# Backward edge part of a two-layer graph network: ten steps deep, pair layout, spilled row statistics, gate and count off TensorE, equal sources merged within 256 edges

### Which function is being tuned?

```python
# layer 0, h = relu(layernorm(x))
k = h @ Wk; q = h @ Wq; v = edge_attr_128 @ Wv                      # 8 heads of 16
e = exp(logits - max over edges of dst); att = e / (sum over dst + 1e-16)
he = segment_sum(v * att, dst)
beta = sigmoid(concat([he, h, he - h]) @ W_beta)
he = beta * h + (1 - beta) * he
x = x + layernorm(relu(layernorm(he, g, b) @ W_ff1) @ W_ff2 + he)
# layer 1, h = relu(layernorm(x)), ssp(v) = softplus(v) - log(2)
W = (ssp(edge_attr_32 @ w_f1 + b_f1) @ w_f2 + b_f2) * edge_weight[:, None]
agg = segment_sum((h @ w_in + b_in)[dst] * W, src)
x = x + ssp(agg @ w_o1 + b_o1) @ w_o2 + b_o2
```

### What does the change do?

Nothing of the result's definition changes. In the forward part the spilled rows take their mean and reciprocal deviation along; the constant sum of GpSimd (`d_base`) moves from lag 2 to lag 3, behind the gathers, with two buffers instead of four. All index columns are loaded at once at the start, the tables of store rows (`put_dram`) and add rows (`row_dram`) are computed once and stored at the end of the forward part. In the backward part the row statistics are read, not computed; two rows lie interleaved so that one statistics instruction covers 256 columns; the gate's dot products are one multiplication on GpSimd, one on VectorE and one sum over 256 columns; softplus's last sum and the result with its base row move to VectorE; the filter's scaling by edge weight moves to ScalarE; the input bias is a product on TensorE. Equal sources are matched within 256 edges, not 512, and the earlier ones are counted by mask and sum on VectorE. The indirect adds wait for each other in pairs, with two stores between pairs, and in the last part pairs of adds and of gathers alternate. The backward lags reach 10, in rounds of eight ticks, and many tiles have more buffers.

```diff
+    XW = 2 * T * D + 4 * T
+    XD = XW - T * D
+    xd_dram = nc.dram_tensor("xd_dram", [EG * P, XD], F32, kind="Internal").ap()
     q_dram = nc.dram_tensor("q_dram", [P, EG * R], F32, kind="Internal").ap()
+    put_dram = nc.dram_tensor("put_dram", [EG * P, T], I32, kind="Internal").ap()
+    row_dram = nc.dram_tensor("row_dram", [EG * P, 2 * T], F32, kind="Internal").ap()
     lead_dram = nc.dram_tensor("lead_dram", [EG * P, T], I32, kind="Internal").ap()
...
+        all_idx = sb("all_idx", [P, 3, EG, T], I32)
+        all_more = sb("all_more", [P, EG, T])
+        all_put = sb("all_put", [P, EG, T], I32)
+        all_rows = sb("all_rows", [P, EG, 2, T])
...
+                for i, index in enumerate((src_col, dst_col, next_col)):
+                    sp.dma_start(all_idx[:, i], index.rearrange("(g p) t -> p g t", p=P)).then_inc(idx_all, 16)
...
-                    held(sp, sp_passed, f_got[a.slot(U)], a.landed(0, 2 * T))
-                    sp.dma_start(spill(xd_dram, at_p), f_x[:, a.slot(2), T:]).then_inc(f_xd_out[a.slot(U)], 16)
+                    held(sp, sp_passed, f_xn_done, a.done())
+                    sp.dma_start(col_of(xd_dram, at_p), f_xs[:, a.slot(2), T * D:]).then_inc(f_xd_out[a.slot(U)], 16)
...
+                sp.wait_ge(put_all, 3)
+                sp.dma_start(put_dram.rearrange("(g p) t -> p g t", p=P), all_put[:]).then_inc(tables_out, 16)
+                sp.dma_start(row_dram.rearrange("(g p) (a t) -> p g a t", p=P, a=2), all_rows[:]).then_inc(tables_out, 16)
+                sp.wait_ge(tables_out, 32)
...
-                walk(pool, GROUPS, [(EACH, 2, d_base), (SPARSE, 1, f_gathers((0, 1, 2, 3))), (SPARSE, 2, f_gathers((4, 5, 6, 7))),
-                                    (EACH, 0, d_products)], (1, 5), ROUND)
+                walk(pool, GROUPS, [(SPARSE, 1, f_gathers((0, 1, 2, 3))), (SPARSE, 2, f_gathers((4, 5, 6, 7))),
+                                    (EACH, 3, d_base), (EACH, 0, d_products)], (1, 5), ROUND)
...
+                dve.tensor_tensor(all_more[:], all_idx[:, 1], all_idx[:, 2], ALU.is_equal)
+                dve.tensor_copy(all_rows[:, :, 0], all_idx[:, 0]).then_inc(put_all, 1)
+                dve.wait_ge(put_all, 1)
+                dve.scalar_tensor_tensor(all_put[:], all_more[:], float(N + 1), all_idx[:, 1], ALU.mult, ALU.add).then_inc(put_all, 1)
+                dve.tensor_tensor(all_rows[:, :, 1], trash[:].rearrange("p (g t) -> p g t", g=1).to_broadcast([P, EG, T]),
+                                  all_rows[:, :, 0], ALU.subtract).then_inc(put_all, 1)
...
-                def b_before(a):
-                    s = a.slot(2)
-                    held(pool, pool_passed, b_eq_done, a.done())
-                    held(pool, pool_passed, b_tot_done, a.done(2))
-                    for j in range(T):
-                        last = pool.tensor_tensor(b_tri[:, s, j], b_eq[:, s, j * R + j * P:j * R + (j + 1) * P], upper[:], ALU.mult)
-                    last.then_inc(b_tri_done, 1)
...
-                walk(pool, EG, [(EACH, 2, b_result), (EACH, 2, b_filters), (EACH, 4, b_add), (EACH, 2, b_store),
-                                (EACH, 2, b_before)], (1, T))
...
+                def b_add(j):
+                    def step(a):
+                        k = a.slot(U)
+                        if j == 0:
+                            held(pool, pool_passed, b_idx_done, a.done())
+                            held(pool, pool_passed, b_totc_done, a.done())
+                            held(pool, pool_passed, b_added[2], a.landed(1))
+                            held(pool, pool_passed, b_added[3], a.landed(1))
+                        elif j == 2:
+                            held(pool, pool_passed, b_added[0], a.landed())
+                            held(pool, pool_passed, b_added[1], a.landed())
+                        added(pool, agg, b_agg_idx[:, k, j:j + 1], b_tot[:, k, j], AGG_ROWS - 1, True, b_added[j])
+                    return step
+                def b_products(a):
+                    s = a.slot(2)
+                    held(pool, pool_passed, b_u_done, a.done())
+                    held(pool, pool_passed, b_arg_done, a.done(2))
+                    pool.tensor_tensor(half_of(b_prod[:, s], 0), b_u[:, a.slot(U)], wb_h_b, ALU.mult).then_inc(b_uprod_done, 1)
+                walk(pool, EG, [(EACH, 1, b_products)] +
+                     [(SOLO, 10, b_add(0)), (SOLO, 10, b_add(1)), (EACH, 7, b_store(0)), (EACH, 7, b_store(1)),
+                      (SOLO, 10, b_add(2)), (SOLO, 10, b_add(3)), (EACH, 7, b_store(2)), (EACH, 7, b_store(3))], (1, 6, T), ROUND)
...
+                walk(pool, EG, [(SOLO, 3, c_store(0)), (SOLO, 3, c_store(1)), (OCTO, 0, c_gather(0)), (OCTO, 0, c_gather(1)),
+                                (SOLO, 3, c_store(2)), (SOLO, 3, c_store(3)), (OCTO, 0, c_gather(2)), (OCTO, 0, c_gather(3))],
+                     (1, 2, T), ROUND)
...
-                def b_stats(a):
-                    b_xst.on_vector(dve, a, b_x[:, a.slot(U)])
                 def b_dots(a):
+                    s = a.slot(2)
+                    dve.wait_ge(b_he_done, a.done())
+                    dve.tensor_tensor(half_of(b_prod[:, s], 1), tiles(B_HE), wb_he_b, ALU.mult).then_inc(b_prod_done, 1)
+                    dve.wait_ge(b_prod_done, a.done())
+                    dve.wait_ge(b_uprod_done, a.done())
+                    after(dve, b_ex_done, a.done(2))
+                    dve.reduce_sum(b_arg[:, s], b_prod[:, s].rearrange("p (j h) d -> p j (h d)", h=2), axis=mybir.AxisListType.X)\
+                       .then_inc(b_arg_done, 1)
...
+                        last = dve.scalar_tensor_tensor(one_of(b_w[:, s], j), b_u[:, a.slot(U), j], b_beta[:, s, j:j + 1], b_a[:, s, j],
                                                         ALU.mult, ALU.add)
                     last.then_inc(b_w_done, 1)
                     dve.wait_ge(b_w_done, a.done())
-                    b_wst.on_vector(dve, a, b_w[:, s])
+                    for q in range(NP):
+                        last = dve.bn_stats(b_wbn[:, s, q * 6:(q + 1) * 6], b_w[:, s, q * 2 * D:(q + 1) * 2 * D])
+                    last.then_inc(b_wbn_done, 1)
...
                 def b_residual(a):
                     s = a.slot(2)
                     dve.wait_ge(b_o_done, a.done())
-                    after(dve, b_yn_done, a.done(1))
-                    dve.tensor_tensor(b_y[:], b_w[:, s], tiles(B_O), ALU.add).then_inc(b_y_done, 1)
+                    dve.wait_ge(b_rstdw_done, a.done())
+                    after(dve, b_x1_done, a.done(1))
+                    for j in range(T):
+                        last = dve.scalar_tensor_tensor(one_of(b_y, j), b_un[:, s, j], b_root[:, a.slot(U), j:j + 1], tiles(B_O)[:, j],
+                                                        ALU.mult, ALU.add)
+                    last.then_inc(b_y_done, 1)
                     dve.wait_ge(b_y_done, a.done())
-                    b_yst.on_vector(dve, a, b_y)
+                    after(dve, b_lny_done, a.done(2))
+                    for q in range(NP):
+                        last = dve.bn_stats(b_ybn[:, s, q * 6:(q + 1) * 6], b_y[:, q * 2 * D:(q + 1) * 2 * D])
+                    last.then_inc(b_ybn_done, 1)
+                def b_result(a):
+                    s, k = a.slot(2), a.slot(U)
+                    rows = rows_of(b_xs[:, a.slot(DEEP)])
+                    dve.wait_ge(b_rstdy_done, a.done())
+                    after(dve, b_u1_done, a.done(2))
+                    for j in range(T):
+                        last = dve.scalar_tensor_tensor(one_of(b_x1[:, s], j), one_of(b_y, j), b_rstdy[:, s, j:j + 1], rows[:, j],
+                                                        ALU.mult, ALU.add)
+                    last.then_inc(b_x1_done, 1)
+                    dve.wait_ge(b_x1_done, a.done())
+                    for q in range(NP):
+                        last = dve.bn_stats(b_zbn[:, s, q * 6:(q + 1) * 6], b_x1[:, s, q * 2 * D:(q + 1) * 2 * D])
+                    last.then_inc(b_zbn_done, 1)
+                def b_base(a):
+                    s, k = a.slot(2), a.slot(U)
+                    after(dve, b_put[k], a.landed(U, T))
+                    dve.tensor_tensor(b_out[:, k].rearrange("p (q t d) -> p q t d", q=NP, t=2),
+                                      b_x1[:, s].rearrange("p (q d t) -> p q t d", q=NP, t=2), c_b_two, ALU.add).then_inc(b_out_done, 1)
+                def b_softplus(a):
+                    dve.wait_ge(b_ln_done, a.done())
+                    after(dve, b_w2_done, a.done(1))
+                    dve.scalar_tensor_tensor(b_ssp[0:FF, :], bank[0:FF, B_F], 0.0, b_ln[:], ALU.max, ALU.add).then_inc(b_ssp_done, 1)
                 def b_sources(a):
...
+                    s, k, d = a.slot(2), a.slot(U), a.slot(DEEP)
+                    count = b_tot[:, k, :, FF]
+                    dve.wait_ge(b_loaded2[k], a.landed(0, 6))
                     after(dve, b_tot_done, a.done(2))
...
```

(122 more changed lines are left out.)

454 lines of the change are left out of this document (214 added, 240 removed).

### What does the profiler show before the change?

How to read it: one execution, slowest core, us unless ns; L and a number is a source line. 1 busy time by engine, 2 the same in 40 slices (tenths; PEclk the granted TensorE clock), 3 DMA queues, 4 the chain that set the end, 5 groups by cost and what they waited for, 6 DMA issues and landing times. The chain is left out here.

```text
span 4136.9 us, 50773 instructions
## 1 busy us (share of the span) xinstructions
PE 2864.7 (69%) x11374; PEld 1952.1 (47%) x11374; DVE 3007.1 (73%) x9721; ACT 1854.6 (45%) x4708; POOL 2140.1 (52%) x1733
## 2 busy tenths in 40 slices
PE   5677776676777667777774888888888886444443
PEld 3444444444444444444442767667667665222221
DVE  6999998988989899998985888777777772111111
ACT  4454444544444454454443555555555552222222
POOL 5444343334334344344320566666666666888887
PEclk9888888888878888887885666665665665555555
DMA  6522222222222222222212233333223321333333
GB/s 238 186 89 77 80 80 79 75 79 73 81 79 79 75 80 73 81 79 73 81 50 65 59 60 59 59 67 60 59 58 58 58 48 17 31 31 31 32 31 29
DMA packets 232545, 289.52 MB, mean 70 GB/s; under 512 B 119233, under 2 KB 145656, under 8 KB 229158
## 3 DMA queue, kind: packets, MB, share of 16 engines
q1 hardware_dynamic: 147078, 198.64, 15.8%
q0 software_dynamic: 81536, 62.76, 10.8%
q10 hardware_dynamic: 3744, 26.36, 1.6%
HBM read 153.61 MB, written 135.74 MB: 70 GB/s over the span
## 5 line engine op out<-in xcount | busy, mean ns | idle before, releaser
L551 POOL TENSOR_TENSOR room<-room,wb_row 128x1024 f32<-128x1024 f32 x98 | 195.0, 1990 | 1176.1 <-DVE room L684 1176.1
L953 PE MATMUL bank<-w_c,room 128*128 128x128 f32 x3136 | 547.3, 348 | 167.7 <-DVE room L733 167.7
L953 PEld LDWEIGHTS bank<-w_c,room 128*128 128x128 f32 x3136 | 525.8, 261 | 178.6 <-issue 178.6
L940 PE MATMUL bank<-room,w_g 128*128 128x512 f32 x784 | 464.3, 721 | 44.7 <-ACT room L850 44.4
L451 POOL DMA_INDIRECT room<-in_x_dram,room x392 | 410.3, 1047 | 104.2 <-issue 96.4
L858 ACT ACTIVATE room<-bank,z_bias 128x512 f32<-128x512 f32 x392 | 245.8, 677 | 428.5 <-PE bank L940 428.3
L928 PE MATMUL bank<-ident,room 128*128 128x128 f32 x784 | 155.1, 331 | 328.9 <-ACT room L842 328.9
L1511 PE MATMUL bank<-room 128*128 128x64 f32 (+1 forms) x1568 | 352.9, 399 | 0.0
L1145 POOL DMA_INDIRECT out_dram<-room x196 | 307.8, 1570 | 66.6 <-issue 58.6
L1123 POOL DMA_INDIRECT agg<-room x196 | 310.8, 1586 | 60.6 <-issue 54.7
L928 PEld LDWEIGHTS bank<-ident,room 128*128 128x128 f32 x784 | 103.6, 165 | 477.2 <-ACT room L842 388.2
(11 more groups left out here) (192 smaller groups left out, 6581.5 us busy)
## 6 DMA issues: line engine op xcount, KB each, us to landing
room<-in_x_pairs_dram SPq DMA_DIRECT2D x98, 512.0 KB, 4.8
out_dram<-room SPq DMA_DIRECT2D x98, 512.0 KB, 3.1
agg<-zeros ACTq DMA_DIRECT2D x25, 1024.0 KB, 6.4
room<-in_dst_row_dram SPq DMA_DIRECT2D x49, 256.5 KB, 4.1
room<-in_attrT_dram SPq DMA_DIRECT2D x49, 256.0 KB
xd_dram<-room SPq DMA_DIRECT2D x49, 256.0 KB, 3.0
q_dram<-room SPq DMA_DIRECT2D x49, 256.0 KB, 3.0
room<-q_dram SPq DMA_DIRECT2D x49, 256.0 KB, 2.8
```

The lines of the kernel that those rows point to most:

```text
L940: last = pe.matmul(bank[:, D_Z + h], w1_g[:, h * P:(h + 1) * P], d_unT[:, e], start=True, stop=True)
L953: last = pe.matmul(tiles(D_O)[:, j], d_rz[:, e * H2 + h, j * P:(j + 1) * P], w2_c[:, h], start=(h == 0), stop=(h == H2 - 1))
```

### What were the times without the change?

| what | value |
| --- | --- |
| median of 3 runs | 4136.14 us (4132.23 to 4136.61) |
| the profiled execution | 4138.58 us, its span 4136.9 us |
| TensorE (PE) busy | 2864.7 us (69%), x11374 |
| VectorE (DVE) busy | 3007.1 us (73%), x9721 |
| ScalarE (ACT) busy | 1854.6 us (45%), x4708 |
| GpSimd (POOL) busy | 2140.1 us (52%), x1733 |
| indirect add to `agg` (L1123) | 310.8 us, x196, 1586 ns each |
| indirect add to `out` (L1145) | 307.8 us, x196, 1570 ns each |
| mean granted TensorE clock | 0.709 |

### Faster or slower?

Change in run time: +3.6%.

The changed kernel takes 4285.31 us (median of 4 runs, 4281.34 to 4298.25) against 4136.38 us: a ratio of 1.0365, 95% interval 1.034 to 1.039. It is slower by 149 us, where 161 us less had been forecast. Its profiled span is 4279.6 us.

A forecast was written before the change was run, and what follows sets the result against it. VectorE was taken to bound the backward step at 21 us instead of 25: 196 us saved over 49 steps, less about 20 for filling and draining and 15 for tables, 4136 - 161, about 3975 us, range 3880 to 4065 us.

The forecast's parts named there:

- the sentence that left the forward part as it was: Forward part: the prediction left its time as it was, so it added nothing to the sum.
- The step of 21 us that was forecast for the backward part: Backward part: a step falls from 25 us to 21 us, with VectorE 90% busy as the limit.
- 196 saved less 20 given back: Backward part: 49 steps at 4 us each save 196 us; longer filling and draining give back about 20 us.
- 15 had been forecast: Backward part, TensorE's work a step: 21.6 us, less 7 us, plus 0.5 for the bias product, about 15 us.
- 18.9 us forecast: Backward part, VectorE's work a step: loses about 15 us, gains nearly as much in wide operations, sum 18.9 us.
- The strongest opposite case: Backward part: deeper in-order schedules wait on one another, wide operations cost double; step 26 us, kernel 4220 us; slower: chance 0.04.
- wide operations at twice the price: Backward part, within the opposite case: VectorE's wide equality and mask operations run at twice their price of 1.20 us.
- Filling, draining and tables: Longer filling and draining give back about 20 us; loading and storing the index tables whole costs about 15 us.
- The last part: Last part of the kernel: its GpSimd order stays full, so its time was left as it was.

### Why was the prediction wrong?

**The main cause of the measured slowdown** is the forward part, which lost 92 of the 143 us of difference between the profiled spans. GpSimd's constant sum had followed its products and run mostly beside VectorE's statistics; behind the gathers it meets VectorE operations with two SBUF inputs and holds them: a comparison of 0.67 us takes 3.03 us. Putting the sum behind the products in the changed kernel gave back 60 us (4285.31 to 4225.37); making only that change of order in the kernel before cost 229 us (4363.69). Of the 92 us 33 stay lost with the sum behind the products, and their cause is open. The step of the prediction that failed here is the sentence that left the forward part as it was. The moved line was in the diff, and VectorE was 90% busy there, so anything that held it had to show.

The Trainium skill, page "SBUF — State Buffer", section "SBUF: two separate sides", says that VectorE operations in a 2-port performance mode or with two SBUF inputs, the latter only against GpSimd operations that read SBUF, share one port pair with GpSimd under an exclusive lock: whichever starts first has it for its whole instruction, and the other blocks. The trace agrees on who is held: two-input operations wait (3.03 us for 0.67), while statistics with one input keep their time beside GpSimd (410 to 414 ns before and after). It differs on the order: by the records the comparison started 0.36 us ahead of the sum and was held all the same. By that rule the new place of the sum was a rival, with an estimated price of up to 2.4 us, the duration of the sum, per tick.

**The step of 21 us that was forecast for the backward part** failed, and it is the largest part of the miss. From -161 us forecast to +143 us measured between the spans are 304 us: 166 are the backward part (196 saved less 20 given back were forecast, 10 were gained), 92 the forward part, 24 the start and the passage between the parts, 22 the last part. The step stayed at 25.0 us. Two sizes in it were off. TensorE's work of 21.6 us a step fell to 18.2 where 15 had been forecast, about half as far, at nearly the same granted clock (0.62): its remaining products took longer than before, the feed-forward's second ones 431 ns instead of 358, the input products 387 instead of 292, the filter's first 1059 instead of 776. VectorE's was overestimated (18.9 us forecast, 391.81 us over 24 steps or 16.3 measured).

Neither of the two sets the pace. The error is that the busiest engine was taken to set it once the lags are deep. Two rings set it, closed chains of waits within a tick that come back to their own start: one through ScalarE and TensorE, 25.2 us long in the trace, one through VectorE, ScalarE and TensorE, which is nearly as long. Opening one left the time at 4241 us (VectorE's shifts a tick later) or raised it to 4310 us (filter product ahead); opening both gave 4019 us and a step of 19.2 us, which is below the 21 us that were forecast, and VectorE was 85% busy. That 4019 us lies in the forecast range is in part chance, as a shorter step than forecast and a forward part longer than forecast offset each other. The strongest opposite case, in-order schedules that wait on one another, named the mechanism of the backward part, but with a chance of 4 in 100; its second half, wide operations at twice the price, did not occur (1.22 us).

**Filling, draining and tables** were put at 35 us together. The start costs 14.5 us more: three index loads in 16-byte pieces stand ahead of the first rows in the queue and hold it for 0.6, 3.8 and 8.4 us. Between forward and backward part the table stores cost about 20 us: from VectorE's last operation to the first load are 23.8 us, and in the kernel before 3.6. The issues of the changed kernel:

```profile
2318.14 0.69 DVE L694 TENSOR_TENSOR room<-room,bank 128x512 f32<-128x512 f32 x1
2319.23 0.43 SPq L519 DMA_DIRECT2D put_dram<-all_put  x1
2319.71 10.21 SPq L520 DMA_DIRECT2D row_dram<-all_rows  x1
2342.64 0.52 POOL L1146 MEMSET room<- 1x512 f32 x1 [78.75 <-POOLq L990]
```

Nothing of the backward part is in work until they land. That makes about 34 us for the tables, where 15 us were forecast. In the backward part, first to last step took 1104.0 us instead of 1180.6, but the steps behind the last one, until the first gather of the last part, took 166.4 us instead of 99.7: a gain of 77 us, as the first steps start ahead of those before them while the depth fills, of which draining ten steps took back 67. The two together were forecast to cost 20 us.

**The last part** was left unchanged in the sum and took 21.8 us more. GpSimd alternates pairs of adds (1616 ns instead of 1570) and of gathers (1056 instead of 1028), where it had taken four of each. The first two after a switch are the longer ones: gathers 1.07 and 1.05 us against 1.00 for the third and fourth, adds 1.62 and 1.57 us against 1.55. Four of each over 49 steps make 14.5 us. GpSimd's idle time there, 135.7 us instead of 128.7, makes the other 7. That the pairs cause both was not tried.

### What carries over to other kernels?

For a kernel with one fixed order per engine, first write down the order of one tick on all engines and add up every closed ring of waits within the tick; the pace is the longest ring or the busiest engine, whichever is more, and depth in steps opens only the rings whose waits it moves to another tick. When two rings are nearly equal, an edit that opens one shows little or a loss, so such edits have to be judged together. And when a GpSimd elementwise operation moves, look at which VectorE operations it now stands beside. Here the statistics kept their time, two-input operations waited for up to its whole length, and one input alone was no safeguard: a one-input operation of 0.42 us took 2.95 us when the sum met it.

### What was not expected of the hardware?

- TensorE's mean granted clock in the backward part was 0.62 at 25.0 us a step and 0.72 at 19.2 us, on the same work. It does not simply follow the idle time of a step: it was 0.65 with the filter product ahead alone (26.1 us a step, TensorE idle for 8.7) and 0.61 in the kernel before (25.0 us, idle for 3.4). The mean hides which operations get which of the two levels of 1.2 and 2.4 GHz. In the step of the changed kernel that starts at 2862 us the clock is 0.50 throughout but for 2869.3 to 2873.7 us (0.82, then 0.93), and for 2.8 us of these 4.4 TensorE stands idle. With both rings open one stretch from 2868.7 to 2877.2 us has 1.00, and TensorE is busy in 6.3 of its 8.5 us. So operations did not all follow the mean: from 0.62 to 0.72 the products with equal sources (L1613) went from 423 to 355 ns and the feed-forward's first products (L1560) from 996 to 883, but the input products (L1601) from 387 to 414. In the forward part the clock was 0.83 with the sum beside the statistics, 0.79 and 0.75 with VectorE held. What raises it in the denser step stays open.
- The held comparison is recorded from 1233.92 us, 0.36 us ahead of the GpSimd operation that held it (1234.28 us). A gather of GpSimd is recorded up to 1234.25 us. The record of a start does not tell who has the port.
- A store of 10.21 us on the issuing queue (L520) moves 196 KB in pieces of 32 bytes; the store of 98 KB in pieces of 16 bytes ahead of it (L519) was issued in 0.43 us.
